# Loads of the expert weights issued without a wait for the first four gathers

### What does this kernel compute?

```python
h = take(tok_w, x)                                  # 16 x 128 rows of 128
n = layernorm(h)
Q, K, V = n @ Wq.T, n @ Wk.T, n @ Wv.T
d = maximum(|Q|^2 + |K|^2 - 2 Q K.T, 0)
h = h + softmax(-d / (2 lam^2)) @ V
n = layernorm(h)
leaf = products of sigmoid(n @ rw.T + rb) down a tree of depth 3   # 8 leaves
y_e = gelu(n @ w1[e] + b1[e]) @ w2[e] + b2[e]       # e = 0..7
out = h + sum_e leaf_e * y_e
```

### What was edited?

The two waits on the `gathered` semaphores between the last small row and the first load of the weights are gone. The loads themselves, their order, their queue and all other instructions are as before.

```diff
             sp.dma_start(rb_bc[:, :], rb.rearrange("(a n) -> a n", a=1).to_broadcast([P, NODES])).then_inc(bias_in, 16)
-            for i in range(2):
-                sp.wait_ge(gathered[i], 16 * GB // 2)
             for e in range(E):
                 sp.dma_start(w1_raw[:, e, :], w1[e, :, :]).then_inc(weights_in[e], 16)
                 sp.dma_start(w2_raw[:, e, :, :], w2_d[e, :, :, :]).then_inc(weights_in[e], 16)
```

### Where does the old version spend its time?

One profiled execution on the slowest core, in us unless ns is written; L12 is line 12 of the kernel. 1 busy time (PEld: TensorE's weight loads), 2 busy tenths in 40 slices (PEclk: granted clock), 3 DMA queues, 4 the chain that ended last, 5 costly groups with the idle time before them and its releaser, 6 DMA issues.

```text
span 252.1 us, 3536 instructions
## 1 busy us (share of the span) xinstructions
PE 219.4 (87%) x1043; PEld 176.8 (70%) x1043; DVE 192.4 (76%) x340; ACT 171.4 (68%) x241; POOL 86.3 (34%) x74
## 2 busy tenths in 40 slices
PE   0085149799999899999999999999998999999993
PEld 0074028478888687888886878888886888888881
DVE  1446877999689976877779768796798867778684
ACT  2058816396887758886797568767978497785860
POOL 3877996992210422201225222022223122222222
PEclk9999556999999999999999999999999999999998
DMA  1299300070000000810000005300000027000001
GB/s 26 53 329 344 107 0 3 13 324 0 0 3 0 1 1 5 333 42 0 0 0 0 0 0 227 149 0 0 0 0 0 0 52 304 22 3 0 0 0 42
DMA packets 9943, 15.02 MB, mean 60 GB/s; under 512 B 1135, under 2 KB 7598, under 8 KB 8910
## 3 DMA queue, kind: packets, MB, share of 16 engines
q1 hardware_dynamic: 9278, 13.87, 15.4%
q0 software_dynamic: 512, 1.05, 1.5%
q10 hardware_dynamic: 144, 0.00, 0.0%
HBM read 13.80 MB, written 1.11 MB: 59 GB/s over the span
## 4 chain that ended last, share of the span: by engine, by line
PE 59%; DVE 14%; issue 13%; POOL 7%; ACT 4%; DMA 1%; DVEq 1%; POOLq 0%; ACTq 0%
PE hid L845 9%; PE hid L841 8%; PE hid L842 8%; PE y L862 8%; PE y L857 8%; PE y L858 8%; PE pa L782 3%; DVE xn L539 3%; POOL rstd_ffn L332 3%; DVE g_lo L635 2%; POOL h L325 2%; ACT g_hi L450 2%; PE pa L773 2%; DVE g_hi L633 2%; POOL acc L346 2%
## 5 line engine op out<-in xcount | busy, mean ns | idle before, releaser
L442 ACT ACTIVATE g_full<-hid,small_t 128x512 f32<-128x512 f32 x128 | 86.1, 688 | 38.4 <-PE hid L845 34.1
L635 DVE TENSOR_TENSOR g_lo<-g_full,g_hi 128x1024 fp32r<-128x1024 f32 x64 | 88.4, 1388 | 28.8 <-ACT g_hi L450 28.1
L346 POOL TENSOR_TENSOR acc<-acc,part 128x512 f32<-128x512 f32 x27 | 35.5, 1317 | 133.5 <-DVE part L651 133.5
L841 PE MATMUL hid<-x_hi,w_hi 128*128 128x512 f32 x128 | 53.4, 417 | 0.6 <-ACT x_hi L420 0.6
L845 PE MATMUL hid<-x_lo,w_hi 128*128 128x512 f32 x128 | 51.6, 403 | 1.6 <-DVE x_lo L605 1.6
L842 PE MATMUL hid<-x_hi,w_lo 128*128 128x512 f32 x128 | 51.2, 400 | 0.0
L857 PE MATMUL y<-g_hi,w_hi 128*128 128x512 f32 x128 | 51.0, 399 | 0.0
L858 PE MATMUL y<-g_hi,w_lo 128*128 128x512 f32 x128 | 50.4, 394 | 0.0
L450 ACT ACTIVATE g_hi<-g_full 128x1024 fp32r<-128x1024 f32 x44 | 46.7, 1061 | 2.1
L862 PE MATMUL y<-g_lo,w_hi 128*128 128x512 f32 x128 | 40.7, 399 | 1.0 <-DVE g_lo L635 1.0
L845 PEld LDWEIGHTS hid<-x_lo,w_hi 128*128 128x128 f32 x128 | 24.5, 192 | 7.8 <-DVE x_lo L605 2.3
(11 more groups left out here) (116 smaller groups left out, 214.2 us busy)
## 6 DMA issues: line engine op xcount, KB each, us to landing
leaf_bc<-leaf_scratch SPq DMA_DIRECT2D x8, 1024.0 KB, 4.8
w_raw<-in_L_ffn_w_dram SPq DMA_DIRECT2D x16, 256.0 KB, 6.3
out_dram<-h SPq DMA_DIRECT2D x3, 256.0 KB, 2.2
h<-in_L_tok_w_dram,ids_cols POOLq DMA_INDIRECT x16, 2.6
out_dram<-h SPq DMA_DIRECT2D x2, 128.0 KB, 1.8
wv_rows<-in_L_attn_Wv_dram SPq DMA_DIRECT2D x1, 64.0 KB
leaf_scratch<-leaf_t SPq DMA_DIRECT2D x4, 16.0 KB
wqk_rows<-in_L_attn_Wq_dram SPq DMA_DIRECT2D x1, 32.0 KB
```

Source lines behind the costliest of these rows:

```text
L346: nc.gpsimd.tensor_tensor(acc[:, :], acc[:, :], part[:, e % 2, :], ALU.add).then_inc(added, 1)
L442: last = nc.scalar.activation(g_full[:, u % 2, t * N:(t + 1) * N], hid[u % 2][:, t * N:(t + 1) * N], ACT.Gelu, bias=b1_t(e, kp * UT + t))
L635: dve.tensor_tensor(g_lo[:, u % HS, :], g_full[:, u % 2, :], g_hi[:, u % HS, :].bitcast(f32), ALU.subtract).then_inc(g_lo_done, 1)
L841: mm(dst, w_hi, x_hi[:, :], start=True, stop=False)
```

### How fast was the old version?

| what | value |
|---|---|
| time, median of three runs | 253.91 us (253.62 to 254.08) |
| the profiled execution's span | 252.1 us |
| PE busy | 219.4 us (87%) |
| DVE busy | 192.4 us (76%) |
| ACT busy | 171.4 us (68%) |
| POOL busy | 86.3 us (34%) |
| DMA queue q1 (loads and stores) | 13.87 MB, 15.4% of 16 engines' span |
| DMA queue q0 (gathers) | 1.05 MB, 1.5% |
| chain that ended last | PE 59%, DVE 14%, issue 13%, POOL 7%, ACT 4%, DMA 1% |

### What was predicted before the run?

The start was taken as bound by GpSimd's gathers until about 12 us, not by weights. Earlier weights count 0; the fourth gather's delay leaves 0.4 to 1.4 us: 253.9 + 0.8 = 254.7 us, range 253.5 to 257.0.

### Faster or slower?

Change in run time: +1.3%.

| what | before | changed |
|---|---|---|
| time, median of 5 | 253.88 us (253.62 to 254.08) | 256.84 us (256.48 to 258.76) |
| ratio, 95% interval | | 1.013 (1.0111 to 1.015) |
| the profiled execution: time, span | span 252.1 us | 258.76 us, span 256.9 us |

The change makes the kernel slower by 2.96 us in the median. The profiled execution is the slowest of the five; the other four lie between 256.48 and 256.92 us. Its trace shows the mechanism, but somewhat more of it than the median has.

The account below looks back on a forecast made before the run.

Parts of the forecast that it names:

- Having the weights earlier buys nothing: At ScalarE's first use of the expert weights: no idle time in front, so weights 6.4 us earlier count 0.
- The fourth gather's delay reaches the end, less about 0.6 us: At VectorE's statistics and normalization: 0.62 us idle absorbs part; 0.4 to 1.4 us of the delay stay on the path.
- The fourth gather lands 1 to 2 us later: At the fourth gather, sharing DMA engines with the early weights: estimated whole delay 1 to 2 us, queueing included.
- turns: In the DMA engines: a 64 KB gather alternates with as many weight bytes, about 0.4 us at 347 GB/s.
- gathers that stand behind the weights: Alternative in the DMA engines' queues: gathers wait behind weights instead of taking turns, 2 to 4 us more; no chance given.
- order of arrival: Experiments' theory, DMA queues: a gather's bytes wait behind weight bytes issued before it; half the weights ahead gives 255.5 to 256.8 us.
- overlap alone: Experiment's rival: each gather beside the stream loses about 3 to 4 us whatever stands ahead; 256 us or more; no chance given.
- a turn of one row each: Experiments' rival, DMA queues: a gather's packet waits for one weight packet; w2 early near 254.5 us or less; no chance given.

### Why was the prediction too small?

**The cause.** The forecast was 0.8 us more than before, 254.7 us; measured were 2.96 us more, 256.84 us. The changed kernel is slower because the gathers of the first sequences, which every later step waits for, share the 16 DMA engines with the weights, and their bytes wait behind the weight bytes issued before them. The fourth gather landed 2.6 us after its issue in the kernel before and 7.00 us after it in the profiled execution of the changed one. VectorE takes the statistics of the first four gathers in two pairs, so the start of the second pair's tells when the fourth had landed, unless the first pair is late too. The dose shows it. The rows differ in where SyncE waits among the 16 loads, 256 KB each; w1 and w2 are the two weight matrices of an expert, eight loads each:

| loads that SyncE issued before the fourth gather's issue ended | second pair's statistics start | first expert matmul | time against before |
|---|---|---|---|
| none (before) | 11.18 us | 34.10 us | |
| 2 and part of a third (all loads wait for the first two gathers alone, and start at 8.50 us) | 12.27 us (+1.09) | 34.70 us (+0.60) | +0.60 us |
| 4 (two experts' loads ahead, the rest wait for all four gathers) | 12.36 us (+1.18) | 34.79 us (+0.69) | +0.79 us |
| 8 (only w1's loads ahead, w2's wait) | 14.27 us (+3.09) | 36.70 us (+2.60) | +2.65 us |
| 7 and part of an eighth (only w2's loads ahead, w1's wait) | 14.40 us (+3.22) | 36.84 us (+2.74) | +2.67 us |
| 8 and part of a ninth, the rest right behind (the change) | 15.60 us (+4.42, profiled execution) | 38.03 us (+3.93) | +2.96 us, median |

The packets show the same order. Until the first data of the fourth gather moved, the queue of the weights had moved 0.43 MB with two loads ahead of it, 1.94 MB with w1's eight ahead and 1.89 MB in the change; with four loads ahead it had moved 0.99 MB before the second gather's first data. That is 0.8 to 0.95 of the bytes issued ahead.

**"Having the weights earlier buys nothing": right.** ScalarE's first cast has no idle time in front of it in either trace, at 15.25 us before and at 19.20 us after, though the loads start 6.36 us earlier.

**"The fourth gather's delay reaches the end, less about 0.6 us": right, with 0.48 to 0.49 us.** In all five kernels that move loads ahead the shift of the first expert matmul is that of the statistics less 0.48 or 0.49 us. VectorE takes the second pair's statistics before it normalizes the first pair, and GpSimd's later gathers and weight remainders stand behind the inverse deviations, so the whole start moves. The prediction looked at the fourth gather alone; with four loads ahead it was the second gather, 5.33 us from issue to landing, that held VectorE up.

**"The fourth gather lands 1 to 2 us later": the step that failed.** The prediction let the 64 KB of the gather and as many bytes of weights take turns, 0.4 us, and added queueing by guess; of this it forecast 0.8 us to stay on the path (the middle of its own 0.4 to 1.4 us is 0.9). With half of the weights in front the second pair's statistics start 3.09 and 3.22 us later, and 4.42 us later in the profiled execution of the change. The term should have been the bytes ahead, at the rate of the DMA engines. In the kernel before, SyncE takes 3.9 us to issue eight loads; started at the 4.83 us of the forecast, they are all issued by 8.7 us (measured: 8.86 us), before the fourth gather's issue ends at 9.52 us. They are 2.10 MB, or 6.0 us at the 347 GB/s of the kernel before. There the loads, first issued at 11.24 us, had moved 0.70 MB by 15 us, as if they had run at full rate from 1.74 us after that issue; so in the new place they would run from about 6.6 us to 12.6 us, while the fourth gather's bytes moved from 10.2 to 10.9 us in the kernel before. That is an estimate of over 2 us of delay from figures of the kernel before alone. Measured, it was more: with w1's loads ahead 0.10 MB of them still moved after 13 us. The prediction did name gathers that stand behind the weights, at 2 to 4 us more, which holds the measured 256.84 us; but it gave that case no chance of its own, and its forecast rested on turns.

**Turns or order of arrival.** With the loads held until the first two gathers had landed, a gather that moved beside a stream at a share of 0.90 landed 3.68 us after its issue, so overlap alone isn't the price; with only w1's 2 KB rows ahead or only w2's 512 B rows ahead the times are 256.48 and 256.50 us, so it isn't a turn of one row each either. In the changed kernel one packet of a gather moved between 8.4 and 9.7 us, beside 592 of weights, though the second gather had been issued by 7.02 us: 0.48 MB, or 30 KB for each of 16 engines, went by while a gather waited, which turns of a few KB don't explain. All this fits service in the order of arrival; by what means the order is kept, or whether the gather's packets only become ready late beside a stream, no run shows. The Trainium skill, in "DMA: Bandwidth & Descriptors", section "Queues, rings and completion order", says that each DMA engine goes round between the queues at the granularity of a packet of some descriptors. By turns of a like number of descriptors the 2 KB rows should hold a gather up longer than the 512 B rows; the two times here, 0.02 us apart, don't show that, and the measurement decides. The same page's section "Issuing engines are not separate DMA queues" says that transfers started by different engines run on the same 16 DMA engines; the trace agrees, since a gather issued by GpSimd went from 2.6 to 7.00 us behind loads issued by SyncE.

**What stays open.** The profiled execution of the change took 258.76 us, 1.92 us above the median. Its span is 4.8 us longer than before; 3.93 us of that are there at the first expert matmul. The rest goes with a second stretch at a lower clock that the other kernels' traces don't have, shown in these two stretches of the changed kernel (the last columns are TensorE's granted clock, the DMA share and GB/s):

```profile
52.00:54.00 2.00, 2.00 (x9) 1.59 (x8) 1.97 (x2) 0.59 (x1) 2.00 (x2) 0.68 0.04 8
54.00:56.00 2.00, 2.00 (x7) 1.46 (x6) 2.00 (x2) 0.28 (x1) 2.00 (x2) 0.50 0.35 66
```

In the kernel before, and in the four with other places for the wait, the granted clock is 1.00 from 49 to 100 us. In the changed kernel TensorE had been busy for only 0.28 of the 2 us from 50 to 52 us before it fell. The clock of 0.50 is the lower of its two levels, 1.2 GHz; that this second stretch costs the rest is not shown. How late the fourth gather landed in the other four executions was not traced; from the run with only w1's loads ahead (+2.65 us with the statistics 3.09 us late) some 3.4 us is my estimate for the median. The profiled execution has one late packet: of the 32 packets of the fourth gather 29 start from 13.10 to 13.75 us and only two in the next 0.75 us; its last 4 KB start at 14.48 us, 0.8 us behind the other fifteen pieces of 4 KB. With w1's loads ahead all of them start within 0.6 us. Why that packet was late, and whether it is so in other executions, is open.

### What carries over to other kernels?

A load that nothing waits for is not free to start early: here a small transfer on another queue, issued behind it and waited for, landed only when nearly all the bytes issued ahead had moved. So count the bytes issued before each critical transfer, and compare the time they take with the time at which that transfer would have moved alone; where they end later, hold the bulk loads back. Of the places tried, the cheapest was the latest, behind the landing of all four gathers, and even there no engine waited for the weights; a place between the fourth gather's issue and its landing was not tried. Look also at the order in which the consumer takes its inputs, since a late first input can push a punctual second one.

### What did the runs show that was not expected?

- A gather of 64 KB on its own queue took 7.00 us (in the profiled execution) from issue to landing behind eight loads of 256 KB from another engine's queue, for 2.6 us without them.
- 2.1 MB in rows of 2 KB and 2.1 MB in rows of 512 B moved ahead of the wait cost the same, 256.48 and 256.50 us, though the 512 B rows moved more slowly (0.26 against 0.36 MB from 11 to 12 us) and only about seven of their eight loads had been issued ahead of the fourth gather.
- With w1's loads ahead, held-up gathers pass together: 86 packets from 13 to 14 us, as the weights ahead ran out, where one gather has 32.
